# Mixed query groups of the last two head pairs, four row tiles' output projections as chains, and a reordered load of the last residual rows

### What does this kernel compute?

```python
q = split_heads(inputs @ Wq); k = split_heads(inputs @ Wk); v = split_heads(inputs @ Wv)
scores = jnp.einsum('bnqd,bnkd->bnqk', q, k) + position_bias
hidden = jnp.einsum('bnqk,bnkd->bnqd', softmax(scores), v)      # then @ Wo
x = x + attention(layernorm(x))
x = x + bitlinear(gelu(bitlinear(layernorm(x), w1)), w2)
# bitlinear: xq = round(x * 127 / rowmax|x|), w in {-s, 0, s}
```

### Which lines change?

Head pairs 6 and 7 are taken in the order (6,0) (6,1) (6,2) (7,0) (6,3) (7,1) (7,2) (7,3), so that the first query group of the last head pair is number 27 and not 28, and all but the last of these 8 groups take their key tiles in the order that spreads the near ones out. The output projections of tiles 0 to 3 become 8 chains of the same kind as the projections, behind them; a table of passes of its own rules steps 448 to 515, another one puts one more half-chain into steps 352 to 383, and in steps 448 to 459 no chain runs. The residual additions take the place of the chains' copies, and the pieces of the quantization follow each chain's end; two of the transposes of quantized rows are issued inside the loop, at steps 490 and 504, instead of one at 507. On GpSimd's queue the loads of the output projection's weights stand ahead of group 26's reciprocals instead of behind them, the loads of the first residual rows stand behind group 27's normalization, and in front of the end of the first sequence the load of the last rows of xr stands ahead of the next sequence's weights instead of behind them.

```diff
 KEY_ORDER = [key_order(qg) for qg in range(4)]
+LAST_GROUPS = ((HP - 2, 0), (HP - 2, 1), (HP - 2, 2), (HP - 1, 0),
+               (HP - 2, 3), (HP - 1, 1), (HP - 1, 2), (HP - 1, 3))
+def group_of(q):
+    return divmod(q, 4) if q < 4 * (HP - 2) else LAST_GROUPS[q - 4 * (HP - 2)]
+def group_at(hp, qg):
+    return 4 * hp + qg if hp < HP - 2 else 4 * (HP - 2) + LAST_GROUPS.index((hp, qg))
 def unit_of(i):
-    hp, qg, k = i // 64, (i // 16) % 4, i % 16
-    return hp, qg, (KEY_ORDER[qg][k] if hp + 1 < HP else k)
+    hp, qg = group_of(i // 16)
+    return hp, qg, (KEY_ORDER[qg][i % 16] if i < UNITS - NT else i % 16)
 NEAR_COUNT = [0]
...
 EVICT_AT = {16 * q + 17: q for q in range(32)}
-RECIP_AT = {16 * q + (30 if q < 27 else 27 if q == 27 else 23): q for q in range(31)}
+RECIP_AT = {16 * q + (30 if q < 27 else 22 if q == 27 else 23): q for q in range(31)}
 EARLY = 4
-OUT_STEP = 481
-TURN_STEP = 507
+TURN_AT = {490: 0, 504: 1}
 SP_GROUPS = (29,)
...
 LN_AT = 4
-RESIDUAL_AT = {OUT_STEP + 6 + 9 * t + 4 * e: (t, e)
-               for t in range(EARLY) for e in range(2) if t + 1 < EARLY or e == 0}
 PIECES = 6
 AHEAD = 4
-OUT = N_STEPS - OUT_STEP + 1
-OUT_LEFT = N_STEPS - OUT_STEP - 9 * (EARLY - 1) - 4
...
 """.split()
+FULL = range(352, 384)
+FULL_PASSES = """
+    .. 2a 2a 1b 2b 1B 2a 1a 1a 2b 2B 1a .. 2a 1a 2b
+    2B 2a 2a 2b 1b 1B 2a 2a 2b 2B 2a 1a 1a 2b 1b 1B
+""".split()
+TAIL = 448
+TAIL_PASSES = """
+    .. .. .. .. .. ..
+    .. .. .. .. .. .. 1a 1a 1a 1a 1b 1b 2B .. 3a 1a 1b 1b 1b 1B
+    .. 1a 2a 1a 2b 2B 1a 1a 1a 1a 3b 1B 2a 2a 1b 2b .. 1B
+    2a 1a 1a 1b 2b 1B 1a .. 3a 2b 2B 2a 2a 2b .. 1b 1B
+    1a 1a 2a 2b 2b .. ..
+""".split()
 def due(chain):
     kind, u, v = chain
+    if kind == "o":
+        return N_STEPS + 8 * u + 4 * v
     if kind == "qk":
-        return 64 * u + 16 * max(v - 4, 0)
+        return 16 * group_at(u, max(v - 4, 0))
     return 128 * u + 4 + min(KEY_ORDER[0].index(2 * v), KEY_ORDER[0].index(2 * v + 1))
...
               + [("v", _u, _v) for _u in (2, 3) for _v in range(8)])
+N_COPIED = len(CHAIN_LEFT)
+CHAIN_LEFT += [("o", _t, _e) for _t in range(EARLY) for _e in range(2)]
 N_CHAINS = len(CHAIN_LEFT)
...
     _word = FIRST_PASSES[_i] if _i < len(FIRST_PASSES) else PASSES[_i % 32]
+    if _i in FULL:
+        _word = FULL_PASSES[_i - FULL[0]]
+    if _i >= TAIL:
+        _word = TAIL_PASSES[_i - TAIL]
     if _phase <= N_CHAINS and _word != "..":
...
     CHAIN_STEPS.append(len(CHAIN_AT))
+FIRST_V = min(n for n, c in enumerate(CHAINS) if c[0] == "v")
 CHAIN_OF = {c: n for n, c in enumerate(CHAINS)}
...
 PJ = 8 + len(CHAIN_AT)
-PC = 8 + len(CHAINS)
+PC = 8 + N_COPIED
 def chain_made(b, n):
...
 QUANT_AT = []
-for _i in range(OUT_STEP, N_STEPS):
-    _t = len(QUANT_AT) // PIECES
-    if _i > OUT_STEP + 10 + 9 * _t and not (_i < UNITS and is_near(_i)):
-        QUANT_AT.append(_i)
+for _t in range(EARLY):
+    _from = max(QUANT_AT[-1:] + [next(_i for _i in COPY_AT if COPY_AT[_i] == CHAIN_OF["o", _t, 1]) - 1])
+    QUANT_AT += [_i for _i in range(_from + 1, N_STEPS)
+                 if not (_i < UNITS and is_near(_i))][:PIECES]
 def build_nc():
...
                             load_w2(W2_AT[i])
-                        if i == TURN_STEP:
-                            turn_xq(0)
+                        if i in TURN_AT:
+                            turn_xq(TURN_AT[i])
                         if i >= UNITS - NT + LAG + 3 and i % 2 == 0 and i < N_STEPS - 1:
...
                         load_w1(hg)
-                    for t in range(1, EARLY):
+                    for t in range(len(TURN_AT), EARLY):
                         turn_xq(t)
...
                 def normalize(q):
-                    hp, qg = (q // 4) % HP, q % 4
+                    hp, qg = group_of(q % 32)
                     w, count = by_queue(q)
...
                         hp = k // 4 + 2
-                        if k <= 28:
+                        if k < 28:
                             spread(G, 32 * b + k)
...
                                 "p (w d c) -> p w d c", w=2, d=8)).then_inc(wqk_loaded[hp % 2], 16)
+                        if 1 <= k <= 28:
+                            normalize(32 * b + k - 1)
                         if k == 28:
...
                                             ).then_inc(xo_loaded[n % 3], 16)
-                        if 1 <= k <= 28:
-                            normalize(32 * b + k - 1)
+                            spread(G, 32 * b + k)
+                        if k == 26 and b == 0:
+                            G.wait_ge(wch_used, 2 * N_CH)
+                            for j in range(8):
+                                if j == 5:
+                                    for m in range(4):
+                                        G.wait_ge(w1o_stored[m], 16 * 16)
+                                G.dma_start(out=wo[:, j, :], in_=wo_in[:, j, :]
+                                            ).then_inc(wo_loaded, 16)
                         if k <= 28:
                             invert_to_dram(G, 32 * b + k)
-                        if k == 26 and b == 0:
-                            G.wait_ge(wch_used, 2 * N_CH)
-                            for j in range(4):
-                                G.wait_ge(w1o_stored[j], 16 * 16)
-                            for j in range(8):
-                                G.dma_start(out=wo[:, j, :], in_=wo_in[:, j, :]
-                                            ).then_inc(wo_loaded, 16)
                         if k >= 28:
...
                     store_y(NT - 2, 1)
+                    load_xr(NT - 1)
                     if b + 1 < B_CORE:
...
                         load_wv(1)
-                    load_xr(NT - 1)
                     store_y(NT - 1, 0)
...
                             if e == 0:
-                                T.wait_ge(o_made, 32 * b + 28 + t // 4 + 1)
+                                T.wait_ge(o_made, 32 * b + group_at(HP - 1, t // 4) + 1)
                             T.wait_ge(x1_made, 2 * (n - 1) + e + 1)
...
                                     T.wait_ge(wqk_loaded[u % 2], 16 * (4 * b + u // 2 + 1))
-                                if kind == "v" and (u, v) == (2, 0):
+                                if n == FIRST_V:
                                     T.wait_ge(wv_loaded[1], 16 * 4 * (b + 1))
-                                T.wait_ge(pj_copied, PC * b + 8 + n - 1)
+                                if kind == "o" and (u, v) == (0, 0):
+                                    T.wait_ge(wo_loaded, 16 * 8)
+                                    T.wait_ge(o_made, 32 * b + 25)
+                                if kind == "o" and u > 0:
+                                    T.wait_ge(x1_made, 2 * (NT * b + u - 1) + v + 1)
+                                else:
+                                    T.wait_ge(pj_copied, PC * b + 8 + n - 1)
                             for c in chunks:
...
                                 ends = last and c == chunks[-1]
+                                if kind == "o":
+                                    j = 4 * second + c
+                                    if j == HP - 1 and (u, v) == (0, 0):
+                                        T.wait_ge(o_made, 32 * b + group_at(HP - 1, 0) + 1)
+                                    mm = T.matmul(bank[6 + lane],
+                                                  oT[rows64, j, 128 * u:128 * (u + 1)],
+                                                  wo[rows64, j, 512 * v:512 * (v + 1)],
+                                                  start=begins and not second,
+                                                  stop=ends and second == 1,
+                                                  tile_position=(64 * half, 0))
+                                    continue
                                 if kind == "qk":
...
                         mm.then_inc(pj_mm, 1)
-                    def out_proj_pairs(k):
-                        T.wait_ge(woe_mm, OUT * b + k)
-                        for c in range(2):
-                            for e in range(2):
-                                t, r = divmod(k - 4 * e, 9)
-                                if not 0 <= t < EARLY or r == 8:
-                                    continue
-                                n = NT * b + t
-                                j, half = r // 2 * 2 + c, (k + e) % 2
-                                if r == 0 and c == 0:
-                                    if e == 0:
-                                        T.wait_ge(o_made, 32 * b + 28 + t // 4 + 1)
-                                    if t == 0:
-                                        T.wait_ge(pj_copied, PC * (b + 1))
-                                    else:
-                                        T.wait_ge(x1_made, 2 * (n - 1) + e + 1)
-                                rows64 = slice(64 * half, 64 * (half + 1))
-                                mm = T.matmul(bank[6 + e], oT[rows64, j, 128 * t:128 * (t + 1)],
```

(37 more changed lines are left out.)

### What does the profiler show before the change?

One profiled execution on the slowest core, in us unless ns is written; L12 is line 12 of the kernel. 1 busy time (PEld: TensorE's weight loads), 2 busy tenths in 40 slices (PEclk: granted clock), 3 DMA queues, 4 the chain that ended last, 5 costly groups with the idle time before them and its releaser, 6 DMA issues.

```text
span 2189.1 us, 45168 instructions; the slowest of 8 cores (2170.3 to 2189.1 us)
## 1 busy us (share of the span) xinstructions
PE 2090.2 (95%) x14980; PEld 1097.0 (50%) x14980; DVE 1273.2 (58%) x2530; ACT 1350.3 (62%) x1479; POOL 440.0 (20%) x584
## 2 busy tenths in 40 slices
PE   5799999999899999999999999999998999999997
PEld 2355555565454444444444666656655444444443
DVE  5667678888378788885313333333325876655431
ACT  4499989999864332333305999999996433332331
POOL 0012232332421111211110232322231211111000
PEclk9899999999999999999999999999999999999999
DMA  9577657665375755654660111111015764354332
GB/s 220 143 217 228 172 137 187 185 182 166 90 199 145 162 152 152 165 163 111 134 149 1 27 31 26 31 31 26 21 46 172 157 144 110 97 125 107 92 78 68
DMA packets 273228, 265.57 MB, mean 121 GB/s; under 512 B 200624, under 2 KB 225648, under 8 KB 272752
## 3 DMA queue, kind: packets, MB, share of 16 engines
q1 hardware_dynamic: 232272, 148.79, 29.0%
q0 software_dynamic: 40064, 113.68, 18.3%
q10 hardware_dynamic: 672, 0.21, 0.0%
HBM read 183.22 MB, written 47.69 MB: 105 GB/s over the span
## 4 chain that ended last, share of the span: by engine, by line
PE 82%; DMA 6%; DVE 4%; issue 3%; ACT 2%; DVEq 2%; POOL 1%; SPq 1%; ACTq 0%; POOLq 0%
PE PS L1081 20%; PE PS L1065 19%; PE PS L1028 17%; PE PS L927 9%; PE PS L957 8%; PE PS L907 4%; PE PS L966 2%; ACT ew L1156 2%; DMA wch<-w1t_in 2%; PE PS L841 1%; PE PS L859 1%; DVEq L1409 1%; DMA xr<-x_dram 1%; PE PS L992 1%; DVE oTu L1366 1%
## 5 line engine op out<-in xcount | busy, mean ns | idle before, releaser
L1156 ACT ACTIVATE ew<-PS 128x1024 bf16<-128x1024 f32 x1024 | 980.7, 1028 | 75.6 <-PE PS L927 64.4
L1165 ACT ACTIVATE h<-PS,sxc 128x512 bf16<-128x512 f32 x256 | 173.7, 687 | 474.9 <-PE PS L1081 461.1
L1081 PE MATMUL PS<-w1q,xqT 128*128 128x512 fp8e4 x2048 | 447.2, 379 | 0.0
L1065 PE MATMUL PS<-w2q,hqT 128*128 128x512 fp8e4 x2048 | 446.6, 379 | 0.0
L927 PE MATMUL PS<-qT,kT 64*128 64x512 bf16 x2048 | 433.0, 380 | 6.4 <-ACT ew L1156 2.0
L1028 PE MATMUL PS<-ew,vt 64*65 64x512 bf16 (+3 forms) x2560 | 401.8, 346 | 7.8 <-DVE ew L1476 4.7
L1028 PE MATMUL PS<-ew,vd 64*65 64x512 bf16 (+3 forms) x2304 | 360.0, 344 | 9.9 <-DVE ew L1476 9.9
L957 PE MATMUL PS<-ln1T,wqk 64*128 64x512 bf16 x1792 | 355.3, 379 | 5.1 <-DVE vd L1326 2.6
L1065 PEld LDWEIGHTS PS<-w2q,hqT 128*128 128x128 bf16 x2048 | 200.5, 98 | 241.6
L1081 PEld LDWEIGHTS PS<-w1q,xqT 128*128 128x128 bf16 x2048 | 200.3, 98 | 241.7
L1476 DVE TENSOR_TENSOR ew<-ew,tab 128x436 bf16<-128x436 bf16 (+2 forms) x352 | 155.6, 445 | 213.4 <-ACT ew L1156 213.2
(11 more groups left out here) (114 smaller groups left out, 1574.3 us busy)
## 6 DMA issues: line engine op xcount, KB each, us to landing
wch<-w1t_in SPq DMA_DIRECT2D x64, 512.0 KB, 5.3
wch<-w2t_in SPq DMA_DIRECT2D x64, 512.0 KB, 4.5
ln1T<-x_in POOLq DMA_DIRECT2D x32, 512.0 KB, 5.2
x_dram<-ln1T POOLq DMA_DIRECT2D x32, 512.0 KB, 3.8
xr<-x_dram POOLq DMA_DIRECT2D x64, 256.0 KB, 3.8
y_out<-xr POOLq DMA_DIRECT2D x64, 256.0 KB, 6.6
recB<-rec_dram POOLq DMA_DIRECT2D x62, 256.0 KB, 3.7
wqk<-wqk_in POOLq DMA_DIRECT2D x16, 512.0 KB, 6.6
```

What stands on the lines that cost most here:

```text
L1065: mm = T.matmul(bank[4 + e], hqT[n % 2][:, j, :], w2q[:, j, 512 * e:512 * (e + 1)], start=(j == 0), stop=(j == 31))
L1081: mm = T.matmul(bank[hg % 4], xqT[:, dc, 128 * t:128 * (t + 1)], w1q[:, hg, dc, :], start=(dc == 0), stop=(dc == 7))
L1156: S.activation(out=ew[i % NEW].rearrange("p a c -> p (a c)"), in_=PS[:, 1024 * (i % 2):1024 * (i % 2 + 1)], func=AF.Exp, bias=-SHIFT, scal ...
L1165: S.activation(out=h[n % 2][:, 512 * hg:512 * (hg + 1)], in_=bank[hg % 4], func=AF.Gelu, bias=0.0, scale=sxc[:, n:n + 1]).then_inc(f1_gelu, 1)
```

### How long did it take before?

| | |
|---|---|
| time, median of 3 runs | 2206.71 us (2188.84 to 2231.94) |
| the profiled execution's own time | 2190.67 us |
| its span, slowest core | 2189.1 us (cores 2170.3 to 2189.1) |
| TensorE (PE) busy | 2090.2 us, 95% of the span |
| ScalarE (ACT) busy | 1350.3 us, 62% |
| VectorE (DVE) busy | 1273.2 us, 58% |
| GpSimd (POOL) busy | 440.0 us, 20% |
| chain that ended last, by engine | PE 82%, DMA 6%, DVE 4%, issue 3% |

### What was predicted before the run?

TensorE and ScalarE together were taken to set the pace; 22 us from the attention ends plus 4 from the xr rows gave -26 us on 2189. It expected 2172 us, between 2156 and 2200 8 times in 10.

### What happened to the run time?

New time over old: 1.0064, so slower.

The kernel takes 2217.88 us, the median of 20 runs, beside 2207.74 for the kernel before in the same runs. The ratio is 1.0064, with a 95% interval of 1.0039 to 1.0089: slower by about 14 us. The ratio leaves out the runs in which the cores of a die ran at a lower clock, so it is not the quotient of the two medians. The profiled execution took 2214.34 us with a span of 2212.7.

What follows compares the result with a forecast made beforehand.

Steps and rivals of the forecast that it cites:

- 22 us less in the ends of the two attentions: Last 35 steps of each attention: of at most 16.7 us a sequence, about 11 stay won, 22 in all.
- 4 us a sequence for the quantization and the waits for residuals: End of each attention: VectorE's four-tile quantization between chain ends gives back 4 us in residual waits and steps above 0.95 us.
- 16.7 us a sequence faster: Steps from 481 to the feed-forward part: 50.0 us, 33.3 at 0.95 us a step, so at most 16.7 can go.
- the extra half-chain: Steps 352 to 383: one more half-chain, 8 pairs of matmuls, gives back about 2 us as an estimate.
- The pace of 0.95 us a step: Last undisturbed 100 us of the second sequence: TensorE 98%, ScalarE 99% busy, 105 exponentials; applied to the last 35 steps.
- The wait for the query group: Step 481: TensorE waits 11.9 us for group 28; projections now start at 460, tied to group 27, ready 16 steps earlier.
- The rival of the prediction: Attention ends: VectorE's order keeps the tail at 50 us, early weights delay sequence one 10 us; about 2210 us, no separate chance.
- The last rows of xr: Between sequences: asking for them earlier removes up to 4.4 us of the next sequence's first values waiting on VectorE; counted as 4.

### Why was the prediction wrong?

**The main cause.** The forecast of 22 us less in the ends of the two attentions came to nothing, because VectorE takes over there as the limit. It has to add the residual of four row tiles and quantize them in the same steps in which it makes the near products and copies out the sums, all in order. With the quantization of these tiles cut to a fraction (statistics, scaling and maximum over 32 of each 512 columns, one Newton step instead of three), the changed kernel fell from 1.0064 to 0.9989 (0.9977 to 1.0002) of the time before, and the last 51 steps from 66.5 and 68.7 us to 59.4 and 59.1. In the same set of runs the changed kernel with full quantization, and only a store and a load moved on GpSimd's queue, took 1.0067. So the pieces cost 7 and 10 us a sequence. The prediction had put 4 us a sequence for the quantization and the waits for residuals together, and this is the step that failed: the last steps were to run 16.7 us a sequence faster by the pace of undisturbed steps, less these 4, that is 12.7, and took 0.1 and 3.8 us more. The same cut in the kernel before gave 4 to 5 us a sequence: VectorE was close behind TensorE's visible wait, and the change put more pieces (22 for 16) and a fourth tile's rows in front of the end of the loop. The near products are not what was added: both kernels have 17 of them in these steps.

**Where the 40 us between forecast and measurement lie** (26 less in the sum, 14 more measured): 29 in the last 51 steps of the two sequences, 5.5 at the reciprocal of group 27, 2.4 in the extra half-chain, 0.4 at the seam between the sequences; some 2 are not found. The stated 2172 us is not quite the sum's number either: 26 us off the 2189 us of the profiled run are 2163, off the median of 2206.71 they are 2181.

**The pace of 0.95 us a step.** It was carried over from a stretch where VectorE is 34% busy to one where it is 64 to 75% busy with work that others wait for. On core 7 the waits of PE on GpSimd's product and on the residual, 17.6 us, did vanish but for 0.5, as was said; waits on VectorE's near products and copies, 28.0 us more over the whole span, replaced them.

**The wait for the query group.** That the projections, started earlier and tied to group 27, would have their data in time was right in the changed kernel, but only with the group's reciprocal taken earlier on VectorE. A group's sums become a product by way of a reciprocal and DRAM: from the end of the copy to the end of the product, group 28 took 18.6 and 17.0 us in the kernel before, and group 27 took 20.5 and 13.5 us in the changed one. The group that is needed came 16 steps sooner, but its first user also came 12 steps sooner (step 469 instead of 481). With VectorE's reciprocal of group 27 taken 5 steps later, as in the kernel before, TensorE waited for GpSimd again (5.7 us in the first sequence of core 3), and the 6.3 us won between groups 27 and 28 there were lost between 28 and 29 (26.3 us for 19.6). With it 5 steps earlier, VectorE stands at it in the first sequence, while 4 MB of weights fill the queue: 5.5 us between groups 27 and 28. With the weights put back behind group 26 the stall grew to 10 us (25.9 us for 15.8). The prediction had a delay by the weights only in its sentence on the other side, at 10 us, and gave it no term in the sum.

**The rival of the prediction** (the last 35 steps again at 50 us, the first sequence delayed by the weights, 2210 us, no faster) is what happened in kind, in both halves: the last 51 steps took the same in the first sequence and 3.8 us more in the second, and the first sequence was delayed by 5.5 us where the rival had 10.

**The extra half-chain** of the projections in steps 352 to 383 was put at 2 us a sequence; alone on the kernel before it cost 3.6 and 2.9 us between groups 21 and 23, with under 1 us back behind it. TensorE is busy 30.9 of 31 us there (core 7 of the kernel before, second sequence), so work moved into these steps is paid in full, and little is refunded where ScalarE sets the pace.

**The last rows of xr**, loaded ahead of the next sequence's weights and put at 4 us, were right: alone they gave 0.9981 (0.9967 to 0.9995), and the seam fell from 528.2 to 524.6 us.

**Late rows of tile 3.** Not foreseen: GpSimd's queue loads them behind the sums of group 30, and VectorE waits for them in order, 4.5 us on core 3 at the end of the second sequence. The load ahead of the sums shortened the last 51 steps by 2.5 and 4.4 us, which the whole time, 1.0067 (1.0039 to 1.0095), does not show. With the quantization cut as well these rows weigh more: VectorE then waits 8.8 us for them, and on the three cores where the earlier load did not lengthen the interval 30 to 31 of the second sequence in another way (15.7 to 16.1 us), its last 51 steps took 52.3, 52.6 and 56.3 us, where the median with the quantization alone cut was 59.1. So of the 20.5 us by which the changed kernel's 68.7 us exceed the 48.2 us that 16.7 us less would have given, 9.6 go with the quantization and up to 6.7 more with the rows' wait; at least 4 stay open.

Of the 14 us of the whole time, 12 are told by the intervals: 3.5 and 2.9 for the half-chain, 5.5 for group 27's reciprocal, 0.1 and 3.8 for the last 51 steps, less 3.6 at the seam between the sequences. What the rest is stays open.

### What carries over to other kernels?

When the longest wait of the bounding engine is taken away, price the stretch behind it by the in-order engine that serves it, piece by piece with its waits, and not by the pace of a quiet stretch elsewhere. A producer moved forward by one group gains little slack if its consumer moves forward as well; measure the latency from one to the other first. A small transfer that an in-order engine waits for should not share a queue position with megabytes of weights, on either side of them.

### What did the runs show of the hardware?

VectorE's smallest operations with two inputs in SBUF can be held until GpSimd's multiplication beside them ends. On core 3 of the changed kernel one 128 x 1 operation started at 1660.44 and took 1.23 us, where the same one took 0.16 us 1.6 us later:

```profile
1660.44 1.23 DVE L1224 SCALAR_TENSOR_TENSOR nr_y<-nr_b,nr_y 128x1 f32<-128x1 f32 x1
...
1662.04 0.16 DVE L1224 SCALAR_TENSOR_TENSOR nr_y<-nr_b,nr_y 128x1 f32<-128x1 f32 x1
```

GpSimd's pair of multiplications:

```profile
1659.08 2.58 POOL L703 TENSOR_TENSOR oT<-oTu,recB 64x512 bf16<-64x512 f32 x2 [15.16 <-DMA recB<-rec_dram]
```

It ends at 1659.08 + 2.58 = 1661.66, VectorE's operation at 1661.67. In the kernel before the same is seen once at this place, 1665.88 and 1665.90. The Trainium skill, SBUF — State Buffer, "SBUF: two separate sides", says that a VectorE operation with two SBUF inputs and a GpSimd operation that reads SBUF lock each other out of a shared pair of ports for a whole instruction; the trace agrees.

The clock of two neighbouring cores at once was lower for some 150 us, mostly early in the first attention, in several runs of both kernels. On core 4 of the changed kernel it was 0.81 from 150 to 250 us and 0.85 on the mean from 150 to 300, with 356.9 us from group 0 to group 21 where the median core took 338.8; on cores 4 and 5 of the run with the half-chain alone this stretch took 358.2 and 356.1. In the run with the weights put back it came on cores 2 and 3 in the last feed-forward part, which took 518.5 and 515.3 us from its first matmul to the end where cores 0, 1 and 4 to 6 took 495.1 to 495.2. The cores so touched are some 15 to 20 us later than the others, more than anything that this change moved. In the comparison of the two kernels, 10 of the 12 runs of the changed one behind the ratio had such a pair, with a mean clock of 0.974 to 0.978. It is not what makes the changed kernel slower: with group 27's reciprocal put back, the ratio was 1.0064 too, and there no core had a mean clock under 0.986 in the runs behind the ratio, of either kernel. Nothing in the runs shows what sets it off.
